# Decoder of two layers: six a-units in flight, hash buckets transposed in place, and row maxima subtracted as three bf16 parts

## The diff under test

Six slots of a-jobs until the 24th unit, five for the last eight, four of b-jobs. The sixth slot has no buffers of its own: its tiles are cut from the tails (columns 4352 and up) of the four `big` tiles, which a-jobs no longer use, because the bucket probabilities `hb` now stand where the transposed buckets and `probs` stand, and are transposed in place. The first job of a b-slot waits, ahead of writing `wvt`, for the last job of the sixth slot. Maxima: VectorE writes each maximum as a sum of three bf16 values beside each other, so 24 instead of 8 rows of each group of 32 go through maxT, and the shift matmuls have bf16 operands over 24 rows. `ORDER` and `BANKS` are new for the new slots.

```diff
-SLOTS = 5
+SLOTS = 6
...
 def jobs():
-    at = (UNITS % SLOTS) % min(B_SLOTS, SLOTS)
-    units = [("a", n, n % SLOTS) for n in range(UNITS)] + [("l", 0, SLOTS - 1)]
-    units += [("b", n, (at + n) % min(B_SLOTS, SLOTS)) for n in range(UNITS)]
+    most, own = (SLOTS - 1, B_SLOTS) if SLOTS > B_SLOTS else (SLOTS, SLOTS)
+    first = UNITS * 3 // 4 // SLOTS * SLOTS
+    units = [("a", n, n % SLOTS if n < first else (n - first) % most) for n in range(UNITS)] + [("l", 0, most - 1)]
+    units += [("b", n, (UNITS - first + n) % most % own if SLOTS <= B_SLOTS else (UNITS - first + n) % own)
+              for n in range(UNITS)]
...
-        minus = sb("minus", [P, TU, S])
+        minus = sb("minus", [P, TU, S], BF16)
...
+        split = [x.bitcast(BF16).rearrange("p (k j x) -> p k j x", k=2, j=4) for x in rden]
...
-        probs = part(2048, 4096, "p (t f) -> p t f", t=TU)
-        hash_T = [part(2048 + 1024 * n, 3072 + 1024 * n, "p (i t) -> p i t", i=QUAD) for n in range(2)]
-        hb = part(4096, 6144, "p (t f) -> p t f", t=TU)
-        spread = part(4096, 4608, "p (i t) -> p i t", i=QUAD)
-        mT = [t[:, 4608:4736] for t in big]
+        hb = [[t[:, 2048 + 1024 * k:3072 + 1024 * k] for k in range(TU)] for t in of_first]
+        if extra:
+            hb.append([big[2 + k][:, 4352:5376] for k in range(TU)])
+        hash_T = [[[x[:, 512 * n:512 * (n + 1)].rearrange("p (i t) -> p i t", i=QUAD) for x in tiles] for tiles in hb]
+                  for n in range(2)]
+        probs = hb
+
+        spread = [t[:, 0:256].bitcast(BF16).rearrange("p (i t) -> p i t", i=QUAD) for t in kexp_at]
+        mT = [t[:, 512:640] for t in kexp_at]
...
+        def tail_free(eng, at, i):
+
+            if SLOTS > own_slots and i < 2 and at.n < own_slots:
+                sixth = max((j for j in JOB.values() if j.slot == SLOTS - 1), key=lambda j: j.turn)
+                at.wait_ge("placed", 0, None, sixth)
+                eng.wait_ge(sem["saved", SLOTS - 1], 16 * (sixth.turn + 1))
+                eng.wait_ge(sem["scattered", SLOTS - 1], 16 * TU * (sixth.turn + 1))
...
-                m = dve.tensor_reduce(tmask[:, t:t + 1], ident[:].rearrange("p (j x i) -> p x j i", x=8, i=QUAD)[:, t],
+                m = dve.tensor_reduce(tmask[:, t:t + 1], ident[:].rearrange("p (x t i) -> p t x i", t=TU, i=QUAD)[:, t],
                                       AX.XY, ALU.add)
...
-                    done(dve.tensor_reduce(smax[u][:].rearrange("p (j x) -> p j x", j=4)[:, :, 0:8], sc, AX.X, ALU.max),
-                         "smax")
+                    top, rest, least = (smax[u][:].rearrange("p (j x) -> p j x", j=4)[:, :, 8 * k:8 * (k + 1)] for k in range(3))
+                    follow(u, dve.tensor_reduce(top, sc, AX.X, ALU.max))
+                    follow(u, dve.tensor_copy(split[u][:, 0], top))
+                    dve.tensor_tensor(rest, top, split[u][:, 0], ALU.subtract)
+                    follow(u, dve.tensor_tensor(split[u][:, 1], top, split[u][:, 0], ALU.subtract))
+                    done(dve.tensor_tensor(least, rest, split[u][:, 1], ALU.subtract), "smax")
...
-                                        m = mm(bank(b0 + j)[q, f], hash_T[0][u][r, g, k], hash_T[1][u][r, g, k],
+                                        m = mm(bank(b0 + j)[q, f], hash_T[0][u][t][r, g, q], hash_T[1][u][t][r, g, q],
                                                start=False, stop=True, skip_group_check=True)
...
-                                r = slice(32 * j, 32 * j + 8)
+                                r = slice(32 * j, 32 * j + 24)
                                 m = mm(bank(b0 + j)[q, 256 * t:256 * (t + 1)], minus[r, t, :],
                                        spread[u][r, :, S * bb:S * (bb + 1)], start=False, stop=True,
                                        skip_group_check=True)
```

More of the change, by code:

```diff
@@ new lines @@
+    sp=("01234501234500110221334425534005110221332445350045121203367667714266774667766775566776637706677406677667756677"
+        "11667766772066776632776637766417766477667726676354001102213344230011202167667766277667766667733667766773006677"
+        "66776677011667766776677166776677667766227766772677337773000111222333000111222333000111222333000111222333000111"
+        "2223330001112223012"),
+    pe=("00100011110202222013103300230231213450045321014001422410125304004253251101303510503210110202141323040114013423"
+        "13421251043405210025415402234523023154520341441135155223353123340145440552403042320342520405455145121215030015"
+        "32451014253325020320441011212033400101414032022532105055130351123125512313200002011224124040423133421524342511"
+        "52353351045454030031413503545344321320510432224344345545141225100054055341541303530503120231102002354204503502"
+        "13244321321430121032311101221212555454252323324252035404142000431233414235333535453040534103123540521034024450"
+        "54514122446470657067411545251606274076715151034565463076717502650607257607541543103064506727671021032606156737"
+        "54374636021767327334056413670121765712253146327676417150152061467342762174213316436471207607223426362067234734"
+        "71430633611067237417343616426437732766464453477654167615542375742367606452370574270602650767557212640567107647"
+        "51051506045601653550135100453543020002021201152445023520103433041321141441211203413410123004031324422132412222"
+        "30302324344121211312334314343414304232240230024014001214121020031021202310021012312030020121120310213113012031"
+        "20123232212121332332303300323320332330101010310031132012000001200006310616707337100161161116727011711161363612"
+        "33373330676760223672676701200200006001607067173206726733126722321122626232272161711171011660607772176766733032"
+        "02606727630731011262630230733673733333036360637370007606100600370002721262672236223707667611273167637613103333"
+        "37333167676121111111717272161626372170712207271721213372372272203002222232220000000203310311211111131122301030"
+        "23203333233333303300222222033022301210130310000300000010011333333100133012321201021111011111121122000000211200"
+        "12303231213222212222223223311111132231123010302320333323333330330022222203302230121013031000030000001001133333"
+        "31001330123212010211110111111211220000002112001230323121322221222222322331111113223112301030232033332333333033"
+        "00222222033022301210130310000300000010011333333100133012321201021111011111121122000000211200123032312132222122"
+        "22223223311111132231123010302320333323333330330022222203302230121013031000030000001001133333310013301232120102"
+        "11110111111211220000002112001230323121322221222222322331111113223112301030232033332333333033002222220330223012"
+        "10130310000300000010011333333100133012321201021111011111121122000000211200123032312132222122222232233111111322"
+        "31123010302320333323333330330022222203302230121013031000030000001001133333310013301232120102111101111112112200"
+        "000021210012022122221122222222111111111222222222222222"),
@@ new lines @@
+    act=("01000123450110020122121310332023231304545302010044214500400421315151035215021101220130401023343312022111400540"
+        "21345402430130235140451441352512512321352145453052334032242045425412032051003435451542305020313401112031340141"
+        "41204522235000551023512525513200100210102140310324331122425132353314145440015321543554434220313234345255452120"
+        "24300054451430335010031432311050255344052341221310245014203101222125554342532335025014520112034203343120335414"
+        "50430241333125021434520445554114670627254115525034606724704151043656377040656072075541435056403761751210636157"
+        "73503464602077313465214076171252231056767421503561207634722111336461720734234061632730744136062430722117434613"
+        "64173732664347675461213574237442636523704725606542775526204765714050551600640550133005343400215121515044520003"
+        "10321421104121234013043014231324422100123230342301424412112321311434312334222304024420142012300013201021003112"
+        "30120212112031021300201223121123133230330323003223132301330113031022010020300320006310671703316110611011770111"
+        "61633237367603331102067670123000006067107320023116767232130222262623211717011116061707012227676312062761723012"
+        "13126630227337303333330663077030063600000730276126232222736760013736761233033713671623333111217171211616217270"
+        "31217712132037273220132202222230020000000123122011111112031102320320332333233331033032222223310213031031003000"
+        "30000210010333333002132010210211011101111321121000000113203121321322122212222032232111111220310232032033233323"
+        "33310330322222233102130310310030003000021001033333300213201021021101110111132112100000011320312132132212221222"
+        "20322321111112203102320320332333233331033032222223310213031031003000300002100103333330021320102102110111011113"
+        "21121000000113203121321322122212222032232111111220310232032033233323333103303222222331021303103100300030000210"
```

(115 more changed lines are left out.)

104 lines of the change are left out of this document (8 added, 96 removed).

## The computation

```python
def layer_norm_of_sum(x, f): ...
# layer 0
x = layernorm(x + attn_block0(x))   # pre-norm attention of 16 heads of 8, plus an MLP of 512
x = layernorm(x + xattn0(x, ctx))   # 16 heads of 8, keys and values from ctx
x = layernorm(x + moe_top1(x))      # 8 experts of 128-512-128
# layer 1
x = layernorm(x + attn1(x))         # 16 heads of 8, causal, relative bias
x = layernorm(x + xattn1(x, ctx))   # 16 heads of 64, softmax over queries' axis
x = layernorm(x + moe_top2(x))      # 4 experts of 128-512-128, gelu

# attn_block0, the attention with hash buckets
qb = softmax(einsum('bshf,hfn->bshn', q, Whq)); kb = softmax(einsum('bshf,hfn->bshn', k, Whk))   # 32 buckets
logits = einsum('bqhf,bkhf->bhqk', q, k) / sqrt(8) + 0.1 * einsum('bqhn,bkhn->bhqk', qb, kb)
out = einsum('bhqk,bkhf->bqhf', softmax(logits), v)
# xattn0 and attn1 have the same form without buckets; attn1 adds a bias table and a causal mask
```

## The kernel as it stood

| | |
|---|---|
| measured time, median of 3 | 3236.16 us (3231.08 to 3237.75) |
| the profiled execution | 3228.16 us, span 3226.4 us |
| TensorE matmul busy | 2869.6 us, 89% |
| TensorE weight load busy | 2277.1 us, 71% |
| VectorE busy | 2350.0 us, 73% |
| ScalarE busy | 1500.8 us, 47% |
| GpSimd busy | 915.4 us, 28% |
| chain that ended last | TensorE 61%, VectorE 24%, ScalarE 6%, issue 4% |
| granted TensorE clock | 0.931 of full speed, mean |

### Profiler output for the unedited kernel

How to read it: one execution, slowest core, us unless ns; L and a number is a source line. 1 busy time by engine, 2 the same in 40 slices (tenths; PEclk the granted TensorE clock), 3 DMA queues, 4 the chain that set the end, 5 groups by cost and what they waited for, 6 DMA issues and landing times.

```text
span 3226.4 us, 115523 instructions
## 1 busy us (share of the span) xinstructions
PE 2869.6 (89%) x50121; PEld 2277.1 (71%) x50121; DVE 2350.0 (73%) x5926; ACT 1500.8 (47%) x3314; POOL 915.4 (28%) x735
## 2 busy tenths in 40 slices
PE   4888888998888888888899999999999999999996
PEld 3666666666676766666777777777777777777776
DVE  5676777777675767776575677778788787787875
ACT  2434444444443433433545455554555545555453
POOL 2443444443332324442120122212122122222210
PEclk8988888889997988888999999999999999999998
DMA  8007000001232320002233310000000000000000
GB/s 286 6 21 255 12 18 19 11 17 32 75 88 71 86 74 17 15 19 85 80 88 83 87 37 15 10 13 15 8 15 10 13 15 9 15 10 14 15 5 6
DMA packets 176029, 142.96 MB, mean 44 GB/s; under 512 B 24941, under 2 KB 162160, under 8 KB 175528
## 3 DMA queue, kind: packets, MB, share of 16 engines
q1 hardware_dynamic: 150920, 88.51, 9.8%
q10 hardware_dynamic: 20512, 38.67, 3.3%
q0 software_dynamic: 4096, 8.40, 0.9%
HBM read 78.75 MB, written 56.57 MB: 42 GB/s over the span
## 4 chain that ended last, share of the span: by engine, by line
PE 61%; DVE 24%; ACT 6%; issue 4%; SPq 2%; DMA 1%; POOL 0%; DVEq 0%; POOLq 0%
PE ps L1451 7%; PE ps L1296 6%; PE ps L1396 6%; PE ps L1401 3%; PE ps L1442 3%; PE ps L1416 3%; DVE smax L1095 3%; PE ps L1320 3%; PE ps L1258 2%; PE ps L1280 2%; PE ps L1328 2%; PE ps L1378 2%; PE ps L1222 2%; DVE rstd L913 2%; PE ps L1249 2%
## 5 line engine op out<-in xcount | busy, mean ns | idle before, releaser
L692 POOL TENSOR_TENSOR big<-big,xn 128x512 f32<-128x512 f32 x64 | 113.0, 1766 | 629.6 <-DVE xn L1096 629.5
L1451 PE MATMUL ps<-xT,late 128*128 128x256 f32 x1024 | 250.5, 394 | 0.5 <-DVE xn L967 0.3
L673 POOL TENSOR_TENSOR big<-kT,qmask 128x1024 f32<-128x1024 f32 x84 | 159.1, 1894 | 298.1 <-ACT kT L752 223.7
L913 DVE SCALAR_TENSOR_TENSOR rstd<-mv,rstd 128x2 f32<-128x2 f32 x320 | 133.0, 416 | 149.6 <-ACT rstd L735 149.1
L1467 PE MATMUL ps<-late,big 128*128 128x128 f32 x2048 | 239.7, 278 | 0.0
L1467 PEld LDWEIGHTS ps<-late,big 128*128 128x128 f32 x2048 | 233.6, 194 | 4.0 <-issue 0.2
L1296 PEld LDWEIGHTS ps<-vz,big 64*64 64x64 f32 x10752 | 189.1, 149 | 55.0 <-issue 53.4
L687 POOL TENSOR_TENSOR big<-big,dmask 128x512 f32<-128x512 f32 x84 | 87.6, 1043 | 490.8 <-ACT big L771 490.7
L821 ACT ACTIVATE big<-ps,cols 128x256 f32<-128x256 f32 x512 | 201.9, 483 | 36.9 <-PE ps L1451 35.6
L1296 PE MATMUL ps<-vz,big 64*64 64x9 f32 x10752 | 198.0, 209 | 20.9 <-issue 15.6
L776 ACT ACTIVATE big<-ps 128x1024 f32<-128x1024 f32 x168 | 162.4, 1020 | 115.6 <-PE ps L1280 115.6
(11 more groups left out here) (314 smaller groups left out, 7077.9 us busy)
## 6 DMA issues: line engine op xcount, KB each, us to landing
tw<-in_e_w SPq DMA_DIRECT2D x156, 256.0 KB, 3.0
bucket<-tw ACTq DMA_DIRECT2D x2, 18880.0 KB, 59.5
tx<-bucket SPq DMA_DIRECT2D x78, 64.0 KB, 1.8
tb<-in_e_b SPq DMA_DIRECT2D x78, 64.0 KB, 3.4
bucket<-txT SPq DMA_DIRECT2D x78, 64.0 KB, 1.6
xa<-x_kept SPq DMA_DIRECT2D x32, 128.0 KB, 2.4
qT<-in_ctxT SPq DMA_DIRECT2D x32, 128.0 KB, 2.1
out_dram<-xb SPq DMA_DIRECT2D x32, 128.0 KB, 1.9
```

Source lines behind the costliest of these rows:

```text
L913: follow(u, dve.scalar_tensor_tensor(a, mv[u][:, :, 1], LN_EPS[i], y, ALU.add, ALU.mult))
L1451: m = mm(bank(b)[:, UT * (c % 2):UT * (c % 2 + 1)], g_w1[:, e, P * f:P * (f + 1)], xT[u][:], start=True, stop=True)
```

## A guess before measuring

TensorE was taken to bound both parts. From 3236 us, 20 (second part's shorter matmuls), 35 (first part's) and 50 (idle time filled by the sixth unit) were subtracted, giving 3131 us, range 3050 to 3205.

## Timing with the edit

New time over old: 1.0148, so slower.

The changed kernel takes 3284.6 us, median of 4 runs (3276.1 to 3289.41); the kernel before, in the same runs, 3236.91 us. The ratio is 1.0148, 95% interval 1.0123 to 1.0174: slower by 47.7 us, where 3131 us was predicted.

What follows compares the result with a forecast made beforehand.

Steps and rivals of the forecast that it cites:

- TensorE bounds both parts: Whole program: TensorE is the limit, busy 1317.6 of 1520 us in the first part, 1515.4 of 1626 in the second.
- 80 us freed and 55 us gained: Shift matmuls in bf16: TensorE freed about 60 us in the first part, 20 in the second; 35 and 20 counted.
- The split: Gain from shorter shift matmuls by part: 35 us in the first part, 20 us in the second.
- 20 us were taken whole: Second part: hardly any slack, so all 20 us of TensorE freed by bf16 shift matmuls count as time saved.
- VectorE can take it: Scores steps: four added VectorE operations, 0.7 us a step, 67 us over 96 steps, fit since VectorE is busy 1092 of 1520.
- turns into waiting: First part: of 60 us TensorE time freed by bf16 shift matmuls, only 35 are gained; the rest becomes waits.
- The sixth unit in flight was to win 50 us of idle time: First part: a sixth a-unit gives TensorE work while another waits for VectorE, winning 50 of about 200 idle us.
- The tiles in new places only move data: Hash tiles transposed in place: data only goes to other addresses; no time was counted.
- The way to the other side: Operations land on VectorE's queue, sixth slot only lengthens waits, first part's clock falls: about 3260 us; slower by over 0.2%: 0.08.

## Review

### Why the prediction was wrong

**The main cause, stated outright.** The change lost time in two places, and each of its halves alone makes the kernel slower than before. Making the row maxima fit for bf16 matmuls costs VectorE four more operations in each of 96 steps: with the kernel otherwise as before, they cost 89.3 us (3270.8 us with them, 3181.4 without), and the shorter matmuls give back only 56.4. The orders of steps for six units in flight (a unit is 256 tokens; its first half of the work is the a-unit, its second the b-unit) lose 47 us by themselves (3284.4 with the maxima left in float32, 3237.9 before), all of it ahead of the b-jobs: the first b-unit's result comes 63 us later. The two losses overlap. Counted one after the other, -56.4 + 89.3 + 13.9 (the orders on top, 3284.6 less 3270.7) = +46.8 us, and +47.7 was measured; counted the other way, the orders cost 47 us and the maxima then change nothing. The 13.9 us by themselves are not clear of the scatter of the runs; the 47 are, and so is the cost of the orders without the four operations, 74.4 us (3255.9 less 3181.4).

**"TensorE bounds both parts": half right.** It was the busiest engine, 89%, with VectorE at 73%, and that was read as "TensorE is the limit, VectorE can take more". Shortening TensorE's work was indeed worth most of what it freed: with the four operations left out and all else as before, the matmuls that subtract the maxima went from 120.4 to 47.4 us, and the time fell by 56.4. The prediction had 80 us freed and 55 us gained, but its 55 were meant with the operations' cost already taken off, and with them the maxima lost 33 us (3270.8 against 3237.9). That 55 lies near 56.4 is luck. The split was off as well: 20 us were taken whole in the stage of the b-jobs, and there the span from the first to the last b-result fell by 7 us only (1599.1 to 1591.7). Under the new orders the shorter matmuls gained 28.6 us.

**"VectorE can take it": the first step that failed.** The operations were estimated at 67 us of VectorE and taken as mostly hidden, costing no more than the 25 us of the freed time that "turns into waiting". They took 87.9 us of VectorE and 89.3 us of time. 74% busy does not mean that a quarter of VectorE is free: where TensorE and VectorE release each other in turn in a fixed order, idle time of one is often its wait for the other. The chain of waits had warned of it: 24% of it was VectorE before, 32% with the shorter matmuls, and 40% with the four operations. It does not give the size: it was 24% as well under the new orders without the operations, where they cost 28.7 us. It is VectorE's queue that costs, hardly the longer way from the scores to the transposed maxima: with the same operations put behind the signal that releases the transpose, where no other engine waits for them, the kernel took 3268.5 us, against 3270.8 with them ahead of it.

**The sixth unit in flight was to win 50 us of idle time: the second step that failed.** It won nothing at any setting: 13.9 us lost with the four operations, 74.4 without them, 47 with float32 maxima. The a-units did not go through faster. In the kernels without the operations TensorE's idle time between 400 and 800 us rose from 62 to 72 us, at a granted clock of 0.86 instead of 0.92, and its waits for the normalised tiles, the very ones that the sixth unit was to fill, did not shrink (49.0 us with five slots, 57.1 with six). Up to the first b-result the new orders lost 45 to 63 us at every setting. In the b-jobs they won 7 to 34 us, most where the four operations were present; this is how they hid most of these (28.7 us of cost instead of 89.3). Not separated: the sixth slot as such from the particular order of steps and banks written for it, and the lower clock as a cause from the idle time that goes with it. Another order for six slots, or this kind of order for five, wasn't tried, so this cause is known to lie in slots and orders together, ahead of the b-jobs, and no further.

**"The tiles in new places only move data": right.** The prediction gave the hash tiles transposed in place no time. The changed kernel with the slots and orders of before took 3270.74 us, the kernel before with the new maxima alone 3270.77.

**The way to the other side was named, and given too little.** The prediction said that the operations may land on VectorE's queue, that the sixth slot may only let units wait longer, and that the clock may fall with the removed matmuls, for 3260 us, and gave 0.08 to any slowing. The first came true, and so did the second so far as more units in flight brought no more throughput. The third did not as put: taking the float32 matmuls out under the old orders left the clock between 400 and 800 us at 0.92, with 0.88 before; it was low only under the new orders, at 0.86, and at 0.85 with the float32 matmuls kept.

### What to carry to other kernels

Where two engines hand work to each other in fixed order, do not take the idle share of the second busiest as room. Reckon with a cost of anything from nothing to the full duration of what is added; here it came to 89 us for 88 us of work under one order, and to 29 us for 69 us under another (VectorE 2364.4 and 2433.6 us busy).

Ask what the operand of a cheaper matmul costs to make: 56 us were won by the matmuls and 89 lost by the operations that feed them. Ask also whether the operand must be exact. In the attentions with heads of 8 the number subtracted from a query's scores is the same for all its keys, and the weights are divided by their own sum (the column of ones in `vz`), so it cancels, and a maximum rounded to one bf16 value keeps the exponentials in range as well as three parts do. This is argued from the code. The nearest kernel that was timed, with the four operations left out and the matmuls still over 24 rows, took 3181.4 us, the fastest of all and 56 us under the kernel before; one with 8 rows was not tried.

More units in flight are worth trying only where the waits show that no ready work was at hand, and a new fixed order should be timed with nothing else changed, as it can lose more than the thing it was made for.

### What the runs showed that was not expected

**Small VectorE operations with two inputs in SBUF sometimes take ten times as long.** In the kernel before with the new maxima, a subtraction of 128x32 (L964) has a median of 193 ns, a mean of 407 and a longest of 1908. In its timeline (start, us, engine):

```profile
413.88 1.89 POOL L674 TENSOR_TENSOR big<-kT,qmask 128x1024 f32<-128x1024 f32 x1 [1.56 <-ACT kT L750]
415.61 0.21 DVE L963 CAST rden<-smax 128x32 bf16<-128x32 f32 x1
415.74 1.89 POOL L677 TENSOR_TENSOR big<-qT,qmask 128x1024 f32<-128x1024 f32 x1
415.85 1.83 DVE L964 TENSOR_TENSOR smax<-smax,rden 128x32 f32<-128x32 f32 x1
417.60 0.18 DVE L965 TENSOR_TENSOR rden<-smax,rden 128x32 bf16<-128x32 f32 x1
```

L964 began just after GpSimd's L677 and ended with it, and took 1.83 us instead of 0.19. By their own durations the four operations sum to 120.5 us in this execution, not to the 72 us of their medians (96 times 0.181 + 0.193 + 0.183 + 0.191 us). VectorE's busy time rose by less, 87.9 us, as neighbouring instructions overlap a little and some others were shorter (one of 128x2 on `rstd` went from 132.1 to 125.7 us in sum). The Trainium skill, page "SBUF — State Buffer", section "Who interferes with whom", states that a VectorE instruction with two SBUF inputs contends with a GpSimd instruction that reads SBUF, and that the order of issue decides which of the two blocks. The rows above agree with it: L677 began at 415.74 us, L964 at 415.85, and L964 ran until 417.68, just past L677's end at 417.63.

**85 us more of ScalarE stand in the stage that got faster.** The new order on ScalarE puts other steps between the steps of the last mixture more often, so the tables are loaded 99 times in place of 66, twice each time:

```profile
L850 ACT ACT_TABLE_LOAD x99 | 127.0, 1283 | 1.8
L861 ACT ACT_TABLE_LOAD x99 | 127.0, 1283 | 1.7
```

That is 33 x 2 x 1.283 = 84.7 us, all in the stage of the b-jobs, and this stage is the one that got faster (1599.1 to 1584.6 us from the first b-result to the last). ScalarE's share of the chain rose all the same, from 6% to 9%. That the loads cost nothing is not shown, since no run changed them alone; if they cost something, the new orders win that much more in this stage.
